# Rope attention: steps in pairs, score and maxima tiles of two steps ahead of the weightings of the two steps behind, four places for exponentials

**Profile.** How to read it: one execution, slowest core, us unless ns; L and a number is a source line. 1 busy time by engine, 2 the same in 40 slices (tenths; PEclk the granted TensorE clock), 3 DMA queues, 4 the chain that set the end, 5 groups by cost and what they waited for, 6 DMA issues and landing times. The chain is left out here.

```text
span 4504.6 us, 63947 instructions
## 1 busy us (share of the span) xinstructions
PE 3900.0 (87%) x23153; PEld 1781.7 (40%) x23153; DVE 3132.4 (70%) x6988; ACT 2024.5 (45%) x3010; POOL 1104.6 (25%) x944
## 2 busy tenths in 40 slices
PE   6999999889789799999997964549999999999364
PEld 2222222354354422222225444534444444444364
DVE  8899999666666799999975663455556565565444
ACT  2677777521434347777762112314444344443132
POOL 1000000010312100000000124324445554455533
PEclk8999999999899889999998977869999999999577
DMA  4111111200300221111112013310000000000333
GB/s 117 42 43 42 43 42 40 89 27 0 101 1 1 57 74 40 39 42 41 43 37 93 0 50 90 97 47 2 2 2 2 2 2 2 2 2 2 89 98 92
DMA packets 323362, 184.06 MB, mean 41 GB/s; under 512 B 169926, under 2 KB 283258, under 8 KB 323050
## 3 DMA queue, kind: packets, MB, share of 16 engines
q1 hardware_dynamic: 306698, 145.33, 12.2%
q0 software_dynamic: 14624, 34.37, 3.0%
q10 hardware_dynamic: 1728, 0.28, 0.0%
HBM read 109.91 MB, written 68.68 MB: 40 GB/s over the span
## 5 line engine op out<-in xcount | busy, mean ns | idle before, releaser
L723 DVE TENSOR_REDUCE ra_mh<-PS 128x1 f32<-128x512 f32 x2144 | 1342.4, 682 | 96.3 <-PE PS L596 87.0
L676 ACT ACTIVATE ra_p<-PS 128x1024 f32<-128x1024 f32 x1040 | 1011.7, 1021 | 476.2 <-PE PS L603 468.0
L596 PE MATMUL PS<-ra_k,ra_q 72*128 72x512 bf16 x2144 | 751.3, 392 | 21.6 <-DMA ra_q<-q_parts 12.5
L603 PE MATMUL PS<-ra_q,ra_k 75*128 75x512 bf16 x2080 | 622.5, 380 | 1.7
L612 PE MATMUL PS<-ra_p,ra_va 128*32 128x512 f32 x4192 | 570.0, 608 | 0.3
L2278 ACT ACTIVATE ca_p<-PS 128x1024 f32<-128x1024 f32 (+3 forms) x384 | 310.8, 809 | 503.4 <-PE PS L2188 372.7
L2338 DVE TENSOR_REDUCE ca_mh<-PS 128x1 f32<-128x512 f32 (+3 forms) x768 | 388.6, 553 | 185.1 <-PE PS L2148 156.4
L596 PEld LDWEIGHTS PS<-ra_k,ra_q 72*128 72x128 bf16 x2144 | 201.8, 97 | 676.6 <-DVE ra_mh L723 503.0
L2316 POOL TENSOR_TENSOR ca_s<-ca_s,ca_p 128x1024 f32<-128x1024 f32 (+3 forms) x256 | 410.9, 1605 | 211.2 <-ACT ca_p L2278 205.5
L571 POOL DMA_DIRECT2D o_heads<-ra_ot x134 | 70.3, 529 | 1542.5 <-ACT ra_ot L682 1542.3
L2179 PE MATMUL PS<-ca_q,ca_k 64*128 64x512 f32 (+3 forms) x1536 | 340.7, 520 | 0.0
(11 more groups left out here) (268 smaller groups left out, 5363.1 us busy)
## 6 DMA issues: line engine op xcount, KB each, us to landing
ra_k<-k_parts SPq DMA_DIRECT2D x136, 144.0 KB
ra_q<-q_parts SPq DMA_DIRECT2D x136, 144.0 KB
o_heads<-ra_ot POOLq DMA_DIRECT2D x134, 128.0 KB
ao_ot<-o_heads SPq DMA_DIRECT2D x16, 1024.0 KB
f_xg<-expert_tokens SPq DMA_DIRECT2D x56, 256.0 KB, 3.3
expert_outputs<-f_yb SPq DMA_DIRECT2D x56, 256.0 KB, 2.2
expert_tokens<-X SPq DMA_DIRECT2D x28, 256.0 KB, 3.8
q_parts<-rp_parts SPq DMA_DIRECT2D x48, 128.0 KB, 2.4
```

Of the source, the lines that this page charges most:

```text
L596: pe.matmul(PS[:, 5 + place % 3, :], Q[0:KMAX, u, j, t * P:(t + 1) * P], K[0:KMAX, u, j, h * BT:(h + 1) * BT], start=True, stop=True).then ...
L603: mm = pe.matmul(PS[:, j, :], K[0:KROWS, ub, j, (step % KT) * P:(step % KT + 1) * P], Q[0:KROWS, ub, j, (step // KT) * BT:(step // KT + 1) ...
L676: act.activation(PR[:, s % 2, PH * pair:PH * (pair + 1), :], PS[:, PH * pair:PH * (pair + 1), :], ACT.Exp, scale=float(DH) ** -0.5).then_i ...
L723: dve.tensor_reduce(mh[:, pair, c // HALVES, c % HALVES:c % HALVES + 1], PS[:, bank, :], AX.X, ALU.max).then_inc(s_max, 1)
```

**Starting point.**

- time, median of 3: 4510.55 us (4504.37 to 4511.42)
- the profiled execution: time / span: 4506.71 us / 4504.6 us
- PE busy over the span: 3900.0 us (87%)
- DVE busy: 3132.4 us (70%)
- ACT busy: 2024.5 us (45%)
- L723 DVE reductions of tiles, x2144: 1342.4 us, mean 682 ns
- L676 ACT exponentials, x1040: 1011.7 us, mean 1021 ns
- L612 PE weightings, x4192: 570.0 us, mean 608 ns

**Task.**

```python
q = (src @ Wq).reshape(Bb, Tt, H, DH).transpose(0, 2, 1, 3)          # H = 16 heads, DH = 8
k = (src @ Wk_c @ Wk).reshape(Bb, Tt, H, DH).transpose(0, 2, 1, 3)
v = (src @ Wv_c @ Wv).reshape(Bb, Tt, H, DH).transpose(0, 2, 1, 3)
sin, cos = _rope_sincos(Tt, DH)
q = _apply_rope(q, sin, cos)
k = _apply_rope(k, sin, cos)
attn = jnp.einsum('bhqd,bhkd->bhqk', q, k) / np.sqrt(DH).astype(np.float32)
attn = jax.nn.softmax(attn, axis=-1)
sa = jnp.einsum('bhqk,bhkd->bhqd', attn, v)
```

**Patch.** TensorE now goes through two steps at a time: two tiles, scores (step s, pair 0), two tiles, scores (s, pair 1), one tile, scores (s+1, pair 0), one tile, scores (s+1, pair 1), two tiles, and then the weightings of the two steps before (s-2 and s-1) in one block. The exponentials have four places in SBUF in place of two; ScalarE waits for the weightings of four steps before. The two new places also hold the projection's rotated products (`self.t`) before the attention starts. The weighting with zeroed exponentials ahead of the first group and the two memsets for it go, and the copy of the output (bank 4) moves by one step.

```diff
--- before.py
+++ after.py
@@ -230,6 +230,10 @@
         act.wait_ge(self.copied, self.COPIES)
 
 
+
+SLOTS0 = 4
+
+
 def rope(nc, a, g):
 
     with ExitStack() as ctx:
@@ -238,7 +242,7 @@
             Q=sb("ra_q", [P, 2, GH, SEQ], BF16),
             K=sb("ra_k", [P, 2, GH, SEQ], BF16),
             VA=sb("ra_va", [P, 2, KT, GH, VW]),
-            PR=sb("ra_p", [P, 2, GH, BT]),
+            PR=sb("ra_p", [P, SLOTS0, GH, BT]),
         )
         project = Projection(a, g, sb, sem, buffers)
         rope_attention(nc, g, buffers, sb, sem, project)
@@ -259,7 +263,8 @@
         self.wcT = sb("rp_wcT", [self.DC, 2, P])
         self.W = sb("rp_W", [P, 5, D])
         self.ROT = sb("rp_rot", [P, 2, SEQ])
-        self.t = sb("rp_t", [P, 2, 2, 2, BT])
+
+        self.t = buffers["PR"][:, 2:4, :, :].rearrange("p u (h k) s -> p u h k s", h=2)
         self.qk = sb("rp_qk", [P, 2, 2, BT])
         self.res = sb("rp_res", [P, 2, 2, BT])
         self.parts = sb("rp_parts", [P, self.HELD, PARTS, 2, BT], BF16)
@@ -272,7 +277,7 @@
         self.s_st = [sem(f"rp_qk_stored{u}") for u in range(self.HELD)]
         self.s_vst = [sem(f"rp_v_stored{u}") for u in range(self.HELD)]
 
-    SETS = 7
+    SETS = 5
 
     def sync(self, sp, first):
 
@@ -357,15 +362,13 @@
         pool.memset(self.ones[:, :], 1.0).then_inc(self.s_set, 1)
         self.ln.gpsimd(pool)
         pool.wait_ge(self.ln.normed, TPB * NBLK)
-        Q, K, VA, PR = (self.buffers[k] for k in ("Q", "K", "VA", "PR"))
+        Q, K, VA = (self.buffers[k] for k in ("Q", "K", "VA"))
         second = slice(GH // 2, GH)
         pool.memset(Q[0:KROWS, 1, second, :], 0.0).then_inc(self.s_set, 1)
         pool.memset(K[0:KMAX, 1, second, :], 0.0).then_inc(self.s_set, 1)
         pool.memset(VA[:, :, :, :, :], 0.0).then_inc(self.s_set, 1)
         pool.wait_ge(self.s_set, 4)
         pool.memset(VA[:, :, :, :, DH:DH + 1], 1.0).then_inc(self.s_set, 1)
-        pool.memset(PR[:, 0, :, :], 0.0).then_inc(self.s_set, 1)
-        pool.memset(PR[:, 1, :, :], 0.0).then_inc(self.s_set, 1)
 
     def vector(self, dve, maxima):
 
@@ -604,13 +607,14 @@
                                    Q[0:KROWS, ub, j, (step // KT) * BT:(step // KT + 1) * BT], start=True, stop=True)
                 mm.then_inc(s_st[pair], 1)
 
-            def weigh(s, u, pairs=(0, 1), start=None):
-
+            def weigh(k, pairs=(0, 1)):
+
+                s, u = k % STEPS, k // STEPS % 2
                 for pair in pairs:
                     ub, step = behind(s, pair, u)
                     for j in (PH * pair, PH * pair + 1):
-                        mm = pe.matmul(PS[VW * j:VW * (j + 1), 4, :], VA[:, ub, step % KT, j, :], PR[:, s % 2, j, :],
-                                       start=(s % KT == 0) if start is None else start, stop=(s % KT == KT - 1),
+                        mm = pe.matmul(PS[VW * j:VW * (j + 1), 4, :], VA[:, ub, step % KT, j, :], PR[:, k % SLOTS0, j, :],
+                                       start=(s % KT == 0), stop=(s % KT == KT - 1),
                                        skip_group_check=True)
                 mm.then_inc(s_pv, 1)
 
@@ -634,32 +638,37 @@
             pe.wait_ge(project.s_set, project.SETS)
             pe.wait_ge(project.s_one, 16)
             pe.wait_ge(s_va, 1)
-            weigh(0, 1, start=True)
             for it in range(ITERS // 2):
                 for u in range(2):
                     n = 2 * it + u
                     done = 0
-                    for s in range(STEPS):
-                        for pair in range(2):
-                            if s == KT * pair:
-
+                    for s in range(0, STEPS, 2):
+                        done = rings(n, u, it, done, 4 * s + 2)
+                        for i, upto in enumerate((4, 5, 6, 8)):
+                            pair = i % 2
+                            if s + i // 2 == KT * pair:
                                 pe.wait_ge(s_mr[pair][u], 16 * PARTS * (it + 1))
-                            scores(n, s, pair, u)
-                            done = rings(n, u, it, done, 4 * s + 2 + pair)
-                        if s % KT == 1:
+                            scores(n, s + i // 2, pair, u)
+                            done = rings(n, u, it, done, 4 * s + upto)
+                        if s % KT == 2:
                             pe.wait_ge(s_of, 2 * n + s // KT + 1)
-                        if s == 1:
+                        if s == 2:
                             pe.wait_ge(s_va, n + 1)
-                        weigh((s - 1) % STEPS, u if s else 1 - u)
-                        done = rings(n, u, it, done, 4 * s + 4)
-
-            for s in range(KT):
+
+                        if n or s:
+                            weigh(STEPS * n + s - 2)
+                            weigh(STEPS * n + s - 1)
+
+            for s in range(0, KT, 2):
                 scores(ITERS, s, 1, 0)
-                if s == 1:
+                scores(ITERS, s + 1, 1, 0)
+                if s == 2:
                     pe.wait_ge(s_of, 2 * ITERS + 1)
-                weigh((s - 1) % STEPS, 0 if s else 1, (1,) if s else (0, 1))
+                for k in (STEPS * ITERS + s - 2, STEPS * ITERS + s - 1):
+                    weigh(k, (1,) if s else (0, 1))
             pe.wait_ge(s_exp[1], STEPS * ITERS + KT)
-            weigh(KT - 1, 0, (1,))
+            for k in (STEPS * ITERS + KT - 2, STEPS * ITERS + KT - 1):
+                weigh(k, (1,))
 
         @block.scalar
         def _(act):
@@ -670,15 +679,18 @@
                                ACT.Copy).then_inc(s_va, 1)
 
             def exps(n, s, pair):
-                e = STEPS * n + s + 1
-                act.wait_ge(s_st[pair], e)
-                act.wait_ge(s_pv, e)
-                act.activation(PR[:, s % 2, PH * pair:PH * (pair + 1), :], PS[:, PH * pair:PH * (pair + 1), :],
+                k = STEPS * n + s
+                act.wait_ge(s_st[pair], k + 1)
+                if k >= SLOTS0:
+                    act.wait_ge(s_pv, k - SLOTS0 + 1)
+                act.activation(PR[:, k % SLOTS0, PH * pair:PH * (pair + 1), :], PS[:, PH * pair:PH * (pair + 1), :],
                                ACT.Exp, scale=float(DH) ** -0.5).then_inc(s_exp[pair], 1)
 
             def output(n, h, rows=slice(0, P)):
-                act.wait_ge(s_pv, STEPS * n + KT * h + 2)
-                act.wait_ge(s_os[h], 32 * n)
+                if n or h:
+                    act.wait_ge(s_pv, STEPS * n + KT * h)
+                if n:
+                    act.wait_ge(s_os[h], 32 * n)
                 act.activation(ot[rows, h, :], PS[rows, 4, :], ACT.Copy).then_inc(s_of, 1)
 
             project.scalar(act)
@@ -690,13 +702,13 @@
                     for s in range(STEPS):
                         for pair in range(2):
                             exps(n, s, pair)
-                        if s % KT == 0:
+                        if s % KT == 1:
                             output(n, s // KT)
                         if s == KT + 4:
                             values(1 - u, 16 * (it + 1 + u))
             for s in range(KT):
                 exps(ITERS, s, 1)
-                if s == 0:
+                if s == 1:
                     output(ITERS, 0)
             output(ITERS, 1, slice(VW * PH, P))
```

**Estimate beforehand.** It took VectorE, idling at each doubled block of weightings because only three PSUM banks hold tiles, to set the cycle: 3.8 us more for 32 groups, 120 us, shaded to 115, giving 4625 us, range 4550 to 4665.

**Outcome.** The edit cost 2.7% of the run time.

The changed kernel takes 4630.13 us (median of 8 runs, 4624.7 to 4640.67) and the kernel before 4507.33 us beside it (8 runs); the ratio is 1.0273, 95% interval 1.026 to 1.0286. It is 2.7% slower, by 123 us.

The account below looks back on a forecast made before the run.

Parts of the forecast that it names:

- TensorE saves about 0.25 us a pair, 64 us in all, if nothing else waits: Joined weightings save TensorE one entry (about 0.1 us) and one drain (0.13 to 0.15 us) per pair of steps.
- The doubled block takes 1.86 to 2.0 us: Estimated time on TensorE for two steps' weightings joined in one block, where one step's weightings take 1.00 us.
- VectorE idles 0.8 to 0.95 us per pair: At the joined weightings, VectorE has 1.86 us of work while TensorE needs 2.7 to 2.8 us until the next reduction.
- The reading of the kernel before: VectorE waits 0.30 us once in most steps, the next tile standing behind the weightings; only 25.9 us in 500.
- The last tile's wait for the read three tiles before closes the cycle: With three PSUM banks for tiles, a pair's last tile waits for VectorE, whose work, turns included, becomes part of the cycle.
- The forecast's sum: Changed kernel's time per group: 64 x 0.62 + 2 x 1.44 = 42.6 us, plus 8 x 0.82, 49.2 us in all.
- the forecast's chain: VectorE's reductions and turns plus its idle time at each doubled block, through three tile banks, set the group's 49.2 us.
- a turn at 1.44 us: VectorE's time for each of two turns in a group's sum, 2 x 1.44; elsewhere the prediction gives 1.33 us.
- The group before was taken as 16 x 2.84 = 45.4 us: Kernel before: 16 steps of 2.84 us each, set by TensorE, make 45.4 us per group.
- steady loss 3.8 us a group: The changed kernel's group takes 3.8 us more than the group before; 120 us for 32 groups.
- A little less at the start, from the dummy weightings and two memsets: Dropping a dummy weighting and two memsets takes a little off the 120 us loss, which is shaded to 115 us.
- Four places for exponentials take away no binding wait: Four SBUF places for exponentials take away a wait that isn't binding; no time is credited to them.

**Why the forecast of 4625 us was right, and where its reason was incomplete.**

In what follows a tile is a 128x512 block of scores from which VectorE takes maxima, a pair is two steps (eight tiles, eight score matmuls and two blocks of weightings), a group is eight pairs, and a turn, twice a group, stands in the place of a tile: the maxima are transposed and split.

The main cause: putting the weightings of two steps into one block keeps TensorE from making tiles for 1.86 us in place of 1.00, while PSUM has only single places for the scores of each pair of heads and three for maxima tiles. VectorE runs dry once per pair, and ScalarE's exponentials are bunched, so that each of these two engines becomes part of a closed chain with TensorE. With only the order on TensorE put back the kernel took 4513 us beside 4504 us of the kernel before; the changed kernel took 4630 us beside 4507 us. So 114 of the 123 us go with the order.

- **TensorE saves about 0.25 us a pair, 64 us in all, if nothing else waits.** Held in part. With half of each reduction and half of each exponential taken out, a pair of eight tiles took 5.43 us in the new order and 5.68 us in the old one, and the new order was the faster kernel, 4448 against 4485 us. But a pair with a turn saved nothing (5.60 against 5.56 us): a group of eight pairs took 44.22 in place of 45.58 us, which is 44 us for 32 groups.
- **The doubled block takes 1.86 to 2.0 us.** Held: 1.86 us from its start to the next tile.
- **VectorE idles 0.8 to 0.95 us per pair.** Held: 0.87 us in the timeline, 74.0 us in 81 waits over 500 us. The tile behind the block didn't go ahead of it, though its bank was free: it started at 719.45 us, and VectorE had read the tile three places before by about 717.6 us (an estimate: six reductions of 0.61 us from 713.94). The Trainium skill states in "TensorE: Matmul & The Clock Gate" (Step-by-step: what each phase is for) that weight loads may be pulled ahead but matmuls stay in program order; the trace agrees with these 1.8 us. The reading of the kernel before was too strong in one point: there VectorE waited 0.30 us in 87 of some 176 steps, in every second one and not in most.
- **The last tile's wait for the read three tiles before closes the cycle.** This step was incomplete. It holds in the pairs with a turn or with nine tiles (before their last tile TensorE waited 0.88 and 0.50 us; the pairs last 6.45 and 6.34 us), which are four of eight in a group. In the four others the last two tiles don't wait at all, and the pair lasts 5.94 us. What ends last there is the wait of the second step's scores for the exponentials of the first (0.28 and 0.63 us): the scores of the second step go into the same banks, four exponentials follow on ScalarE without a gap (3.81 us), and a bank is free only when its exponential has read it. The forecast's sum has VectorE's chain only; it put the wait for ScalarE, 45% busy over the whole program, at nothing and gave no reason.
- **Why the number came out all the same.** The two chains are nearly equally long: with the exponentials halved the ordinary pair took 5.74 us, with the reductions halved 5.89 us, with both 5.43 us, and with neither 5.94 us. Halving the reductions gave back about 65 us and halving the exponentials 31 us, both together 175 us (0.9883 against 1.0273). Each chain hides most of what the other would give back. The forecast's sum for a group was 49.2 us and the trace has 49.36 us, but part of this match is luck. With the exponentials halved, where only the forecast's chain is left, a group took 48.58 us: by its own terms the sum was 0.6 us too long, about half of it at the turns. It took a turn at 1.44 us (the trace of the kernel before has 1.33 us from its start to the next reduction), which makes a pair with a turn 6.60 us long; it took 6.46. The wait for the exponentials that it lacked adds 49.36 - 48.58 = 0.78 us. Over 32 groups the two errors are about 20 and 25 us, and they cancel nearly.
- **The group before was taken as 16 x 2.84 = 45.4 us.** It is 45.76 us, since one step in eight holds a fifth tile (3.15 us); one in eight has a turn and is a little shorter (2.72 us). That made the forecast's steady loss 3.8 us a group in place of 3.60, 120 us in all in place of 115.
- **A little less at the start, from the dummy weightings and two memsets.** Wrong in sign. With only the order on TensorE put back 9 us of loss stayed, and 8 us stayed when the dummy weightings and memsets were put back too (4516 beside 4509 us). In the first attention TensorE still had 0.50 of its clock from 120 to 125 us, where the kernel before had 0.72; why the rise comes later is not shown. This error of the start and the one above, of the group before, have opposite signs and about the same size.
- **Four places for exponentials take away no binding wait.** Held: in the kernel with only the order put back, which keeps the four places, VectorE's wait (25.9 us in 87 waits from 200 to 700 us) and the steady step (2.84 us) are those of the kernel before.

**What to carry to other kernels.**

A longer block on the engine that runs in program order saves its own entry and drain, but every other engine must be carried over it by what it holds in its buffers. Here 3 tiles of 0.61 us were 1.83 us of work against 2.7 us from the last tile's release to the next tile's reduction (1.83 us and the 0.87 us of idle time). More tile banks alone would not have made this change pay: with the reductions halved TensorE no longer waited for a tile bank, and the kernel was still 1.3% slower than the one before (4559 beside 4500 us). The Trainium skill, "PSUM — Partial Sum Buffer" (Specifications (TRN2)), gives eight banks of 512 float32 values per partition; this kernel's four score banks, one output bank and three tile banks, each 512 float32 values wide, are eight too, so both more tile banks and more score banks would have to come from elsewhere. No run here tried it. Follow each single-place buffer round its loop, also on an engine that is half idle, before counting what a reordering saves.

**What the runs showed of the hardware that was not expected.**

TensorE's granted clock stayed at its lower level (0.50, that is 1.2 GHz) through a stretch in which the trace has it busy all the time: with the order on TensorE and the dummy weightings put back, from 115 to 125 us, mostly with bf16 matmuls of 72 and 75 rows, behind a block of float32 weightings of zeros at 114.73 us. (The ends of matmuls are modelled in the profile, so this busy time is no measure of how full the engine was.) In the first attention it left 0.50 behind the first block of real weightings, from 120 to 125 us in the kernel before and from 130 to 135 us in the changed one, and was at 1.00 (2.4 GHz) 5 us later. But the first real block is not shown to be the cause. With only the order put back, in the second attention, the 5 us that began 3.7 us behind its start (1621.33 us) still had 0.53. In the kernel before with both halvings, whose dummy weightings take exponentials of 1.0 in place of 0.0, the clock was at 0.97 from 113 to 114 us, and the first real block started only at 113.89 us. What brings the rise is left open. In the kernel with only the order put back the two attentions took 750.2 and 753.0 us in place of 746.9 and 747.1, so the later rise goes with 3.3 and 5.9 us.
